# Linear attention: one GpSimd power for both roots of an input's spread, and the output bias as a one-row product on TensorE

## What was changed

One GpSimd power over a tile of two bases by two exponents now writes both roots, and VectorE's use of the second root waits on the same semaphore as the first. GpSimd's addition of the output bias is gone, as is VectorE's addition of the bias's share of the logits; instead both biases are put into one row once, and TensorE begins each output product with the product of a row of ones and that row.

```diff
-        rstd_in = sb("rstd_in", [128, 4, 2])
-        std_in = sb("std_in", [128, 4, 2])
+        roots_in = sb("roots_in", [128, 4, 2, 2])
+        rstd_in, std_in = roots_in[:, :, 0, :], roots_in[:, :, 1, :]
+        out_bias = sb("out_bias", [1, GATED])
...
+                nc.gpsimd.tensor_copy(out_bias[:, 0:C], o_bias[0:1, :])
+                nc.gpsimd.tensor_copy(out_bias[:, C:], bias_gated[0:1, :]).then_inc(bias_placed, 1)
...
+                def roots(n):
+                    pool.wait_ge(spread_in_ready, n + 1)
+                    nc.gpsimd.tensor_scalar(raised_in[:, n % 2], spread_in[:, n % 2, :, 1], LN_EPS, None, ALU.add)\
+                        .then_inc(eps_in_added, 1)
+                    pool.wait_ge(eps_in_added, n + 1)
+                    nc.gpsimd.tensor_tensor(roots_in[:, n % 4], raised_in[:, n % 2, None, :].to_broadcast([128, 2, 2]),
+                                            power[:], ALU.pow).then_inc(rstd_in_ready, 1)
...
-                def add_bias(n):
-                    pool.wait_ge(in_normed, n + 1)
-                    at = tokens[:, 2 * n:2 * n + 2, :]
-                    nc.gpsimd.tensor_tensor(at, at, o_bias[:, None, :].to_broadcast([128, 2, C]), ALU.add)\
-                        .then_inc(bias_added, 1)
...
                     if not odd and runs(n + 3):
-                        root(n + 3, spread_in, raised_in, rstd_in, spread_in_ready, eps_in_added, rstd_in_ready)
-                        nc.gpsimd.tensor_tensor(std_in[:, (n + 3) % 4], raised_in[:, (n + 3) % 2], power[:, 1],
-                                                ALU.pow).then_inc(std_in_ready, 1)
+                        roots(n + 3)
                     if odd and runs(n - 3):
                         root(n - 3, spread, raised, rstd, spread_ready, eps_added, rstd_ready)
-                    if odd and runs(n + 2):
-                        add_bias(n + 2)
...
                     for a in range(2):
-                        mm = nc.tensor.matmul(out_part(a), normedT[:, a, :], w["o"][:], start=True, stop=True)
+                        nc.tensor.matmul(out_part(a), consts["ones"][0:1, :], out_bias[:], start=True, stop=False)
+                        mm = nc.tensor.matmul(out_part(a), normedT[:, a, :], w["o"][:], start=False, stop=True)
...
-                    dve.wait_ge(std_in_ready, n + 1)
+                    dve.wait_ge(rstd_in_ready, n + 1)
...
-                    dve.wait_ge(bias_added, n + 1)
...
-                        link(nc.vector.tensor_tensor(own, own, bias_gated[:, None, :].to_broadcast(few), ALU.add))
```

More of the change, by code:

```diff
@@ L1096, in attend_linear @@
         zeros_set = sem("zeros_set")
-        bias_added = sem("bias_added")
         stats_in_ready = sem("stats_in_ready")
@@ L1127, in attend_linear @@
         rows_ready = sem("rows_ready")
-        std_in_ready = sem("std_in_ready")
+        bias_placed = sem("bias_placed")
         values_gated = sem("values_gated")
@@ L1318, in project_out @@
                         pe.wait_ge(tokens_ready, n)
+                    if n == 0:
+                        pe.wait_ge(bias_placed, 1)
                     for a in range(2):
-                        mm = nc.tensor.matmul(out_part(a), normedT[:, a, :], w["o"][:], start=True, stop=True)
+                        nc.tensor.matmul(out_part(a), consts["ones"][0:1, :], out_bias[:], start=True, stop=False)
+                        mm = nc.tensor.matmul(out_part(a), normedT[:, a, :], w["o"][:], start=False, stop=True)
                     mm.then_inc(out_projected, 1)
```

## What the kernel has to compute

```python
x = ...                                   # tokens, 128 channels; _ln_t subtracts the mean, divides by sqrt(var + 1e-5)
def _L3_attn_ref(x, Wq, Wk, Wv, Wo, bo):
    q = relu(x @ Wq) + eps                # 8 heads of 16
    k = relu(x @ Wk) + eps
    v = x @ Wv
    out = causal_linear_attn(q, k, v)     # per head: sum over n <= i of (q_i . k_n) v_n, over the sum of the weights
    return out @ Wo + bo
def _L3_ffn_ref(x, Ws, bs, W1, b1, W2, b2):
    logits = x @ Ws + bs                  # x is the normalised sum of the tokens and the attention's output
    routes = argmax(softmax(logits))
    ...
```

## Where the time went without the edit

| what | value |
|---|---|
| time, median of 3 runs | 858.41 us (854.4 to 858.81) |
| the profiled execution | 856.38 us, span 854.6 us, mean granted clock 0.908 |
| busy over the span: PE, DVE, ACT, POOL | 79%, 72%, 48%, 52% |
| first and last causal mask of the stage end near | 597 us, 725 us |
| last scatter issued at | 747.27 us |
| busy from 610 to 620 us: PE, DVE, POOL | 9.86, 5.75, 6.53 of 10 us |
| busy from 690 to 700 us: PE, DVE, POOL | 7.62, 7.63, 9.11 of 10 us |

### One profiled run, no edit

How to read it: one execution, slowest core, us unless ns; L and a number is a source line. 1 busy time by engine, 2 the same in 40 slices (tenths; PEclk the granted TensorE clock), 3 DMA queues, 4 the chain that set the end, 5 groups by cost and what they waited for, 6 DMA issues and landing times. The chain is left out here.

```text
span 854.6 us, 20823 instructions
## 1 busy us (share of the span) xinstructions
PE 673.5 (79%) x6993; PEld 504.0 (59%) x6993; DVE 619.5 (72%) x1737; ACT 407.6 (48%) x790; POOL 444.4 (52%) x600
## 2 busy tenths in 40 slices
PE   1678899999999998987546998765978787259994
PEld 0254566666666665654436888653756565159992
DVE  4754577878877878886697888776477777647764
ACT  1543555656665455442454666511755555034432
POOL 0436012222248887887207777604767887715551
PEclk9879999999999999997657999996998999569995
DMA  7900000000000000001001222505200000122216
GB/s 210 330 31 1 3 3 2 2 3 3 2 4 3 3 22 15 15 16 32 13 0 44 54 54 54 45 1 163 64 2 11 17 14 20 53 64 70 62 47 197
DMA packets 42315, 37.37 MB, mean 44 GB/s; under 512 B 8947, under 2 KB 34536, under 8 KB 42212
## 3 DMA queue, kind: packets, MB, share of 16 engines
q1 hardware_dynamic: 35300, 24.55, 10.0%
q0 software_dynamic: 4800, 9.40, 4.9%
q10 hardware_dynamic: 2112, 2.10, 0.8%
HBM read 26.76 MB, written 9.46 MB: 42 GB/s over the span
## 5 line engine op out<-in xcount | busy, mean ns | idle before, releaser
L934 DVE TENSOR_REDUCE attend_negmax<-ps 128x4 f32<-128x1024 f32 (+1 forms) x128 | 139.5, 1090 | 74.9 <-PE ps L738 74.3
L869 ACT ACTIVATE attend_prob<-ps 128x1024 f32<-128x1024 f32 (+1 forms) x128 | 110.9, 867 | 139.4 <-PE ps L748 139.4
L738 PE MATMUL ps<-attend_key,attend_query 32*128 32x256 f32 (+2 forms) x1024 | 124.8, 360 | 13.2 <-DVE attend_negmax L934 12.1
L748 PE MATMUL ps<-attend_query,attend_key 32*128 32x256 f32 (+2 forms) x1024 | 125.9, 362 | 1.6 <-ACT attend_prob L869 1.6
L738 PEld LDWEIGHTS ps<-attend_key,attend_query 32*128 32x128 f32 x1024 | 79.6, 184 | 53.8 <-issue 46.0
L1907 POOL DMA_INDIRECT sums_xs<-table,sums_source x79 | 76.7, 971 | 56.5 <-DVE sums_source L1839 32.7
L748 PEld LDWEIGHTS ps<-attend_query,attend_key 32*128 32x128 f32 x1024 | 89.0, 186 | 2.9 <-issue 2.8
L1622 PE MATMUL ps<-sums_xT,sums_own 128*128 128x128 f32 x632 | 84.3, 281 | 0.0
L1622 PEld LDWEIGHTS ps<-sums_xT,sums_own 128*128 128x128 f32 x632 | 78.9, 196 | 0.0
L664 POOL TENSOR_SCALAR attend_raised<-attend_spread 128x2 f32<-128x2 f32 x32 | 7.4, 232 | 126.3 <-DVE attend_spread L994 126.3
L2140 POOL DMA_INDIRECT outputs<-expert_y,expert_token x39 | 37.9, 972 | 50.3 <-DVE expert_y L2246 46.4
(11 more groups left out here) (367 smaller groups left out, 1593.5 us busy)
## 6 DMA issues: line engine op xcount, KB each, us to landing
attend_query<-attend_negmaxT SPq DMA_DIRECT2D x512, 0.5 KB
w<-in_L_ffn_w SPq DMA_DIRECT2D x1, 4096.0 KB, 27.9
expert_xs<-slots SPq DMA_DIRECT2D x39, 64.5 KB, 1.9
x<-in_x ACTq DMA_DIRECT2D x4, 512.0 KB, 7.3
table<-rows SPq DMA_DIRECT2D x16, 128.0 KB
experts<-in_L_ffn_W SPq DMA_DIRECT2D x1, 2048.0 KB, 9.0
experts<-in_L_ffn_W SPq DMA_DIRECT2D x4, 512.0 KB, 10.0
rows<-outputs SPq DMA_DIRECT2D x8, 256.0 KB, 5.2
```

The source lines that it names most:

```text
L738: return nc.tensor.matmul(ps[:, SCORE + i, at:at + width], query[rows, n % 3, odd, a * 128:(a + 1) * 128], key[rows, n % 3, odd, from_:fro ...
L748: return nc.tensor.matmul(ps[:, KEY_SCORE + i, at:at + width], key[rows, n % 3, odd, b * 128:(b + 1) * 128], query[rows, n % 3, odd, from_ ...
L869: nc.scalar.activation(of_pair(t // 4, t % 4)[:, :, 0:wide], ps[:, KEY_SCORE:KEY_SCORE + 2, 0:wide], ACT.Exp).then_inc(prob_ready, 1)
L934: last = nc.vector.tensor_reduce(out=negmax[:, s % 2, 0:4].rearrange("p (a r) -> p r a", a=2), in_=ps[:, SCORE:SCORE + 2, 0:2 * width].rea ...
```

## Timing with the edit

Change in run time: -1.5%.

The kernel after took 844.25 us (median of 4 runs, 842.24 to 845.38) against 856.4 us for the kernel before on the same chip (median of 4 runs, the three of the table above and one more): a ratio of 0.9848, 95% interval 0.9818 to 0.9877. The profiled execution took 844.12 us, with a span of 842.4 us.

The account below looks back on a forecast made before the run. The prediction took GpSimd as the fullest engine once finished tokens are being scattered. It summed 8 us won less 2 us lost to 6 us, and forecast 852.5 us, between 844.5 and 860.0.

Parts of the forecast that it names:

- GpSimd is the fullest engine: Linear-attention stage, nine images from 621 to 705 us: GpSimd loses about 1.05 us per image, winning 0.9 of each 9.2, 8 us.
- The addition ran beside VectorE's rows: VectorE's normalisation of finished rows took 1.78 us for two tiles beside GpSimd's addition; some should go, no size given.
- TensorE pays: First images of the linear-attention stage: one-row products cost another 0.57 us a pair on the path; about four images, 2 us lost.
- Then TensorE and VectorE bound it: Nine images from 621 to 705 us: TensorE and VectorE, both above 7 us of work per image, limit the gain.
- The way to the slower side: Four-element power costs as much as two, products delay VectorE's values 0.57 us in 16 images: 861 us; slower by over 0.5%, 0.09.

## Afterwards

### Why the prediction fell short

The main cause of the gain is that VectorE is no longer held by GpSimd's instructions: held means that an instruction of VectorE has started and ends only when one of GpSimd has ended, long after its usual time. In the kernel before, the normalisation of finished rows and the small steps that choose each token's expert were held for 14.5 us in the linear-attention stage; in the kernel after for 0.8 us, and the stage is 12.5 us shorter. For the addition it is shown by two runs that differ in one instruction: 0.72 us per image given back to GpSimd as an addition over 256 columns made the kernel after 11.7 us slower (by the ratios to the kernel before, 0.9985 and 0.9848) and VectorE was held for 10.8 us; the same 0.72 us as a power of two elements, beside which VectorE runs freely, made it 3.3 us slower, with 1.8 us held. The two kernels themselves took 855.46 and 847.87 us, so some 8 us of the addition's price was not its time on GpSimd, and what the two profiles show in its place is the hold (TensorE's granted clock differs little, 0.97 and 1.00 from 650 to 700 us). Taking the addition away is not all of it: with the one-row products left out of the kernel after, about half of the gain was left (ratio 0.9921 instead of 0.9848) and 8.7 us of hold were back. Nor is time held time lost one for one: with the addition moved to another slot 3.9 us of the hold went and the time stayed (ratio 1.0003).

- *GpSimd is the fullest engine, and taking 1.05 us per image off it wins 0.9 us in each of nine images, 8 us.* This is the step that failed: the sum counted GpSimd's own time alone and put what its instructions hold on VectorE at nothing. GpSimd's saving was as computed (0.72 us for the addition; two powers of 0.71 and 0.70 became one of 1.05), but the nine images won 12.3 us, 9.06 to 7.70 us each, and the whole change 12 us where 6 were forecast. GpSimd's time was the smaller part: 0.72 us per image of it, put back as a power, cost 3.3 us, which is not clear of the noise. The single power by itself, a third of the saving, left the time where it was (ratio 1.0014, 0.9992 to 1.0037), though VectorE was held 2.6 us longer with it, which may have eaten some. And where GpSimd seemed to set the pace it was partly waiting: from 650 to 700 us it was busy 40.8 of 50 us, and in every second image it waited 2.05 us for VectorE's measurement of the input, which VectorE began late after its 1.78 us hold.
- *The addition ran beside VectorE's rows, 1.78 us for two tiles; some of that should go too.* The mechanism was right and had no price in the sum. Undisturbed the two tiles take 0.6 us; over all finished rows the hold was 16.4 - 9.8 = 6.6 us, and 7.7 us more lay in the choosing steps, the addition of 32 columns above all, which averaged 0.99 us instead of 0.19.
- *TensorE pays, half a microsecond in each of the first images, 2 us.* The price of the products was too low there: the four products now take 1.62 us where two took 0.57, so 1.05 more and not 0.57. The first seven slots lost 0.7 us in all (22.3 to 23.0 us), all of it in their last image, which took 7.40 us instead of 6.64. Further on they cost nothing on balance: with the products left out the kernel after took 851.36 us and was 0.7% slower, not faster. In that kernel the choosing was held again (0.88 us for the addition of 32 columns), and TensorE, with gaps, was granted 0.93 of its clock instead of 1.00 from 650 to 700 us. Which share is the clock's was not separated. The clock alone does not make the gain. From 620 to 650 and from 650 to 700 us it was 1.00 and 0.97 with the addition put back into the kernel after, and the same with VectorE's addition of the bias's share left out of the kernel before; the stage was still 147.9 and 147.5 us long.
- *Then TensorE and VectorE bound it.* Right for TensorE: it is busy 49.1 of the 50 us from 650 to 700, and VectorE waits 17.7 us for its value products in the stage.
- *The way to the slower side* needed one power of four elements to take as long as two powers of two elements. It took 1.05 us, as estimated.

What decides whether a step is held can be read from the nine profiles of this case. In them, 53 of VectorE's small steps with two inputs in on-chip memory (SBUF) began over 0.5 us into a scatter behind which GpSimd's next instruction was a mask. The 28 that were held all began 0.10 us or more after ScalarE had finished that mask's scores, and ended 0.05 to 0.10 us after the mask; the 25 that ran freely began before the scores were finished or at most 0.07 us after. The hold goes with a mask that is ready behind the scatter. In the kernel before, GpSimd was behind with its masks and their scores lay ready (684.99 us for the mask at 687.05); in the kernel after TensorE sets the pace and they come last (663.87 for the mask at 663.96); with the products left out they lay ready again (660.26 for the mask at 661.29). This fits how the products help without the clock, but no run changed that time alone.

The four products (two of one row, two of 128), in the timeline of the kernel after, from the first to the value product that follows:

```profile
674.21 0.49 PE L1322 MATMUL ps<-linear_out_bias,const_all 1*128 1x136 f32 x2
...
674.64 0.50 PE L1323 MATMUL ps<-wo,linear_normedT 128*128 128x136 f32 x2
...
675.07 0.49 PE L1322 MATMUL ps<-linear_out_bias,const_all 1*128 1x136 f32 x2
...
675.49 0.50 PE L1323 MATMUL ps<-wo,linear_normedT 128*128 128x136 f32 x2
...
675.83 0.63 PE L1256 MATMUL ps<-wv,xf 128*128 128x136 f32 x4
```

On the hold, the Trainium skill, page "SBUF — State Buffer", section "Who interferes with whom", says that VectorE and GpSimd share a pair of ports under an exclusive lock, which a VectorE instruction with two inputs in SBUF needs against a GpSimd instruction that reads SBUF, and which tensor_scalar can need too, while a reduction never does. The traces agree for masks and additions: with the addition moved to another slot, VectorE's multiplication of two SBUF tiles that began 0.21 us into a mask took 0.96 us and ended 0.05 us after it, and the next step ended 0.05 us after GpSimd's addition. In the kernel before, a reduction that began with a mask, at 721.38 us, took its usual 0.19 us, and the comparison behind it took 0.93 us, to 0.04 us after the mask. They differ for the powers, which read SBUF too: of the 94 steps with two SBUF inputs that began inside a power in the nine profiles, none took over 0.20 us, so the powers of this kernel did not hold VectorE.

### What to carry to other kernels

When the mean of a short instruction is 1.6 to 5 times its usual time, as here, look for what holds it, and give its excess over all calls a place in the sum: here that was 14 us, more than the 8 us that the forecast gave to GpSimd's saved time. An instruction moved off GpSimd can be worth its time there plus what it holds on VectorE; moving it to another slot of GpSimd may only hold another step. Work added to an engine that had gaps can pay, as the products on TensorE did here, where the steps behind it ran at other times and the clock stayed up; only leaving it out shows that.

### What the runs showed of the hardware that was not expected

- A power of two elements on GpSimd (0.72 us) does not hold VectorE's rows (0.346 us a tile beside it), an addition over 256 columns of the same length does (0.463 us a tile on average).
- A scatter on GpSimd did not hold VectorE's small steps by itself: one that began 0.65 us into a scatter took its usual 0.19 us in the kernel after, and the 111 that began in the first 0.5 us of one, over the nine profiles, took at most 0.22 us. One that began 0.52 us into a scatter behind which a mask was ready was held through the rest of the scatter and the mask (686.43 to 688.21 us, the scatter from 685.91, the mask to 688.15).
- A product with one row cost no less than one with 128: alternating, the four took 0.43, 0.43, 0.42 and 0.34 us from start to start, where two products of 128 rows took 0.57 us together.
